# Last layer's experts: products of 512 columns for two experts and one sequence

### What does this kernel compute?

```python
def _L3_ffn_ref(hidden_states, Wg, We, be):
    B, S, H = hidden_states.shape
    T = B * S
    x = hidden_states.reshape(T, H)
    probs = jax.nn.softmax(x @ Wg, axis=-1)
    top_vals, top_idx = jax.lax.top_k(probs, TOP_K)       # TOP_K = 2
    gates = top_vals / jnp.sum(top_vals, axis=-1, keepdims=True)
    expert_out = jnp.einsum('th,ehd->etd', x, We) + be[:, None, :]
    tok = jnp.arange(T)[:, None]
    sel = expert_out[top_idx, tok, :]
    out = jnp.sum(gates[..., None] * sel, axis=1)
    return out.reshape(B, S, H)
...
x = x + jnp.tanh(g_ffn[3]) * _L3_ffn_ref(_layernorm(x, axis=-1), L3_ffn_Wg, L3_ffn_We, L3_ffn_be)
```

### What does the change do?

Two neighbouring experts are multiplied at once for one sequence: 512 columns, one bank. The order of the banks alternates between VectorE's and ScalarE's. GpSimd keeps the sums of the odd pairs' two experts apart, over 512 columns for each sequence, and adds them to each other after the last pair.

```diff
@@ -262,7 +262,7 @@
         turn = lg = ln = gates = split = []
     if phase == 5:
         return ([("coef",), ("u",)] + turn + [("tt",)] + ln[0:2] + lg + ln[2:3] + [("bl", 0), ("bl", 1)] + gates + split)
-    ex = [("exs" if e % 2 else "ex", e, half) for e in range(E3) for half in range(2)]
+    ex = [("exs" if p % 2 else "ex", p, b) for q in (0, 2) for b in range(GB) for p in (q, q + 1)]
     extra = {2: [("gt",)], 1: turn, 3: lg, 4: gates[0:1], 5: gates[1:2], 6: gates[2:3], 8: ln[0:1], 10: ln[1:2], 12: ln[2:3]}
     order = [("coef",)]
     for n, e in enumerate(ex):
@@ -533,8 +533,8 @@
         kact = work_k[:, 1024:1024 + KT * GT].rearrange("p (k n) -> p k n", k=KT)
         rgate = region["probT"][:, 0:GB * D].rearrange("p (b f) -> p b f", b=GB)
 
-        side = work_k[:, 1024:2048].rearrange("p (b f) -> p b f", b=GB)
-        scaled_out = work_k[:, 2048:3072].rearrange("p (h b f) -> p h b f", h=2, b=2)
+        side = work_k[:, 1024:3072].rearrange("p (e b f) -> p e b f", e=2, b=GB)
+        scaled_out = work_k[:, 3072:4096].rearrange("p (s e f) -> p s e f", s=2, e=2)
         rv = region["probT"][:, GB * D:2 * GB * D].rearrange("p (b f) -> p b f", b=GB)
         low = work_q[:, 0:GB * P].rearrange("p (b f) -> p b f", b=GB)
         lowT = work_k[:, 0:GT]
@@ -826,12 +826,12 @@
 
             def add_aside(st, stage, at, buf, room, added):
 
-                e, half = at
-                if e > 1:
-                    two = slice(2 * half, 2 * half + 2)
+                p, b = at
+                if p > 1:
+                    pool.wait_ge(a_done, st.a(stage, p, b) + 1)
+                    pool.tensor_tensor(buf[:, :, b, :], buf[:, :, b, :], room[:, b % 2], ALU.add)
                     pool.drain()
-                    pool.wait_ge(a_done, st.a(stage, e, half) + 1)
-                    pool.tensor_tensor(buf[:, two, :], buf[:, two, :], room[:, half], ALU.add).then_inc(added, 1)
+                    pool.tensor_tensor(buf[:, 0, b, :], buf[:, 0, b, :], buf[:, 1, b, :], ALU.add).then_inc(added, 1)
 
             def pool_split(st, stage, at):
 
@@ -1360,13 +1360,12 @@
                         mm.then_inc(d_full, st.d_inc(*key))
                     elif stage in ("ex", "exs"):
 
-                        e, half = at
+                        p, b = at
                         bank = open_d(st, *key) if stage == "ex" else open_a(st, *key)
-                        for b in range(2):
-                            n = slice((2 * half + b) * P, (2 * half + b + 1) * P)
-                            mm = product3(bank[:, b * D:(b + 1) * D],
-                                          [((xhi[:, kt, n], xlo[:, kt, n]), [w[:, kt, e, :] for w in we3_parts])
-                                           for kt in range(KT)])
+                        n = slice(b * P, (b + 1) * P)
+                        mm = product3(bank[:, :].rearrange("p (e f) -> p e f", e=2),
+                                      [((xhi[:, kt, n], xlo[:, kt, n]), [w[:, kt, 2 * p:2 * p + 2, :] for w in we3_parts])
+                                       for kt in range(KT)])
                         if stage == "ex":
                             mm.then_inc(d_full, st.d_inc(*key))
                         else:
@@ -1515,7 +1514,7 @@
                     elif stage == "split":
 
                         if ph in (5, 7):
-                            act.wait_ge(d_full, st.d(*(("bl", 1) if ph == 5 else ("ex", E3 - 2, 1))) + 1)
+                            act.wait_ge(d_full, st.d(*(("bl", 1) if ph == 5 else ("ex", 2, 3))) + 1)
                         act.wait_ge(a_done, st.a("xt", 1, 1) + 1)
                         act.activation(xcur if st.following == 5 else xhi, xnT[:, :, :], ACT.Copy).then_inc(x_hi, 1)
                     elif stage == "hi":
@@ -1538,16 +1537,15 @@
                         ins = act.activation(lowT, bank[:, :], ACT.Copy)
                     elif stage == "exs":
 
-                        e, half = at
-                        if (e, half) == (1, 0):
+                        p, b = at
+                        if (p, b) == (1, 0):
                             act.wait_ge(coef_ready, st.i + 1)
-                        if e > 3:
-
-                            act.wait_ge(side_ready, st.i * (E3 - 2) + e - 5 + half + 1)
-                        dst = side[:, 2 * half:2 * half + 2, :] if e == 1 else scaled_out[:, half]
-                        for b in range(2):
-                            ins = act.activation(dst[:, b, :], bank[:, b * D:(b + 1) * D], ACT.Copy,
-                                                 scale=coef[:, 2 * half + b, e:e + 1])
+                        if p == 3 and b > 1:
+
+                            act.wait_ge(side_ready, st.i * GB + b - 1)
+                        for e in range(2):
+                            ins = act.activation(side[:, e, b, :] if p == 1 else scaled_out[:, b % 2, e, :],
+                                                 bank[:, e * D:(e + 1) * D], ACT.Copy, scale=coef[:, b, 2 * p + e:2 * p + e + 1])
                     elif stage == "gt":
                         ins = act.activation(gateT, bank[0:E3, :], ACT.Copy)
                     elif stage == "ct":
@@ -2040,22 +2038,24 @@
                             ALU.mult, ALU.add).then_inc(d_done, st.d_inc(*key))
                     elif stage == "ex":
 
-                        e, half = at
-                        if e > 0:
-                            dve.wait_ge(d_done, st.d("ex", e - 2, half) + 1)
-                        for b in range(2):
-                            xb = x[:, i, 2 * half + b, :]
-                            ins = stt(xb, bank[:, b * D:(b + 1) * D], coef[:, 2 * half + b, e:e + 1], xb, ALU.mult, ALU.add)
+                        p, b = at
+                        if p > 0:
+                            dve.wait_ge(d_done, st.d("ex", 0, b) + 1)
+                        for e in range(2):
+                            xb = x[:, i, b, :]
+                            if e > 0:
+                                dve.drain()
+                            ins = stt(xb, bank[:, e * D:(e + 1) * D], coef[:, b, 2 * p + e:2 * p + e + 1], xb, ALU.mult, ALU.add)
                         ins.then_inc(d_done, st.d_inc(*key))
                     elif stage == "side":
 
                         dve.drain()
-                        dve.wait_ge(side_ready, (i + 1) * (E3 - 2))
-                        tt(x[:, i], x[:, i], side, ALU.add)
+                        dve.wait_ge(side_ready, (i + 1) * GB)
+                        tt(x[:, i], x[:, i], side[:, 0], ALU.add)
                     elif stage == "be":
                         half, = at
                         two = slice(2 * half, 2 * half + 2)
-                        dve.wait_ge(d_done, st.d("ex", E3 - 2, half) + 1)
+                        dve.wait_ge(d_done, st.d("ex", 2, 2 * half + 1) + 1)
                         ins = tt(x[:, i, two, :], x[:, i, two, :], bank[:, :].rearrange("p (b f) -> p b f", b=2), ALU.add)
                         ins.then_inc(d_done, st.d_inc(*key))
                 if ph == phases - 1:
```

### What did one profiled run look like?

One profiled execution on the slowest core, in us unless ns is written; L12 is line 12 of the kernel. 1 busy time (PEld: TensorE's weight loads), 2 busy tenths in 40 slices (PEclk: granted clock), 3 DMA queues, 4 the chain that ended last, 5 costly groups with the idle time before them and its releaser, 6 DMA issues.

```text
span 1519.6 us, 28792 instructions
## 1 busy us (share of the span) xinstructions
PE 1331.2 (88%) x11554; PEld 1118.1 (74%) x11554; DVE 907.8 (60%) x2028; ACT 584.2 (38%) x1064; POOL 469.2 (31%) x549
## 2 busy tenths in 40 slices
PE   5899999999698999999786786689988799988997
PEld 4677787877587888888665563468877677767997
DVE  5864728366567675766467756855656355544774
ACT  3261534426343233332365441135552265542232
POOL 0260524417374323333334443201110221110332
PEclk9999999999898999999788877799998899996998
DMA  5100000010310212121500000000000000000000
GB/s 201 56 2 1 15 1 15 2 58 33 112 56 31 82 42 79 48 71 42 174 2 2 2 2 1 0 2 30 16 16 1 1 16 16 16 2 1 15 15 28
DMA packets 20452, 49.47 MB, mean 33 GB/s; under 512 B 4760, under 2 KB 11680, under 8 KB 19040
## 3 DMA queue, kind: packets, MB, share of 16 engines
q1 hardware_dynamic: 20320, 47.64, 9.1%
HBM read 45.40 MB, written 2.23 MB: 31 GB/s over the span
## 4 chain that ended last, share of the span: by engine, by line
PE 60%; DVE 15%; issue 11%; ACT 5%; POOLq 4%; POOL 3%; DVEq 2%; DMA 0%; ACTq 0%
PE d_bank L974 12%; PE a_bank L974 9%; PE s_pair L974 9%; PE t_pair L974 4%; PE t_pair L1138 3%; PE t_pair L1254 2%; PE s_pair L1254 2%; PE s_pair L1094 2%; PE d_bank L1094 2%; POOLq L932 2%; PE s_pair L1130 2%; PE a_bank L1185 2%; DVE xn L1715 2%; PE t_pair L1170 1%; PE t_pair L1157 1%
## 5 line engine op out<-in xcount | busy, mean ns | idle before, releaser
L1792 DVE TENSOR_REDUCE cmxs<-s_pair 128x8 f32<-128x1024 f32 x96 | 117.1, 1220 | 70.4 <-PE s_pair L1130 69.3
L1138 PE MATMUL t_pair<-work_q,work_k 32*128 32x128 f32 x1536 | 151.6, 315 | 0.0
L1130 PE MATMUL s_pair<-work_k,work_q 32*128 32x256 f32 x768 | 115.8, 421 | 31.7 <-DVE cmxs L1792 15.8
L1138 PEld LDWEIGHTS t_pair<-work_q,work_k 32*128 32x128 f32 x1536 | 127.3, 203 | 2.3
L846 POOL TENSOR_TENSOR work_k_r<-work_k,work_k_r 128x512 fp32r<-128x512 f32 x56 | 73.8, 1317 | 155.9 <-ACT work_k_r L1525 155.9
L1130 PEld LDWEIGHTS s_pair<-work_k,work_q 32*128 32x128 f32 x768 | 75.3, 200 | 47.4 <-DVE cmxs L1792 23.1
L825 POOL TENSOR_TENSOR rstds<-nv,minus_half 128x4 f32<-128x4 f32 x30 | 32.6, 1086 | 249.6 <-DVE nv L1699 249.5
L875 POOL TENSOR_TENSOR prob<-prob,rden 128x512 f32<-128x512 f32 x64 | 66.5, 1040 | 97.0 <-DVE rden L1809 96.4
L1525 ACT ACTIVATE work_k_r<-work_k 128x512 fp32r<-128x512 f32 x56 | 35.4, 632 | 144.1 <-DVE work_k L1902 125.1
L1135 PE MATMUL t_pair<-c_hi 12*128 12x128 bf16 x768 | 89.0, 228 | 2.0 <-ACT c_hi L1449 1.8
L910 POOL TENSOR_TENSOR c_hi<-cmxs,ones 128x16 bf16<-128x16 f32 x48 | 10.8, 225 | 218.3 <-DVE cmxs L1792 218.0
(11 more groups left out here) (548 smaller groups left out, 4262.6 us busy)
## 6 DMA issues: line engine op xcount, KB each, us to landing
x_hi<-coef_rows SPq DMA_DIRECT2D x16, 512.0 KB, 3.6
c_hi<-coef_rows SPq DMA_DIRECT2D x16, 512.0 KB, 3.8
ctxT<-in_ctxT SPq DMA_DIRECT2D x12, 512.0 KB, 3.5
w_ffn<-in_w SPq DMA_DIRECT2D x3, 1024.0 KB, 7.0
w_ffn<-in_w SPq DMA_DIRECT2D x1, 2304.0 KB, 8.4
work_v<-in_ctx SPq DMA_DIRECT2D x4, 512.0 KB, 3.8
w_ffn<-in_we SPq DMA_DIRECT2D x1, 2048.0 KB
out<-x SPq DMA_DIRECT2D x4, 512.0 KB, 3.1
```

What stands on the lines that cost most here:

```text
L1130: mm_s = pe.matmul(s_pair[:, e, f * 256:(f + 1) * 256].rearrange("p (e k) -> p e k", e=2), qT[strip(r), f, seq], kTm[strip(r), f, :, seq], ...
L1138: mm_t = pe.matmul(t_pair[:, e, m * P:(m + 1) * P], kTm[strip(r), f, m % 2, seq_t], qT[strip(r), f, seq_t], start=False, stop=True)
L1792: dve.tensor_reduce(cmxs[:, j // 2 % 2, 2 * (j % 2):2 * (j % 2) + 2, :], s_pair[:, :, :].rearrange("p e (m k) -> p e m k", m=4), AX.X, ALU.max
```

### How long did it take before?

| | before |
|---|---|
| median of the timed runs | 1518.9 us |
| the profiled execution's own time | 1521.27 us |
| its span | 1519.6 us |
| TensorE matmul busy | 1331.2 us (88%) |
| TensorE weight load busy | 1118.1 us (74%) |
| VectorE busy | 907.8 us (60%) |
| ScalarE busy | 584.2 us (38%) |
| GpSimd busy | 469.2 us (31%) |
| mean granted TensorE clock | 0.923 |
| chain of waits, by engine | PE 60%, DVE 15%, issue 11%, ACT 5%, POOLq 4%, POOL 3% |

### What happened to the run time?

Change in run time: +0.29%.

Over 20 runs each the changed kernel took 1525.61 us (1520.0 to 1531.8) and the kernel before 1521.08 us (1516.24 to 1526.41): ratio 1.0029, 95% interval [1.0017, 1.0042], 4.5 us slower by the medians.

What follows compares the result with a forecast made beforehand. In the last layer's expert products TensorE bounds each group and VectorE's queue the start of the next. 1518.9 + 2.4 (three boundaries) - 0.5 (last group) gave about 1520.8 us, range 1516 to 1526.

Steps and rivals of the forecast that it cites:

- +2.4 us for three boundaries: Last layer's expert products, boundaries between groups: VectorE's +1.0 us less TensorE's 0.2 us, net +0.8 us each.
- Six pairs at 0.16 us more: VectorE between logits and next input: dependent, drained additions take 1.04 us a pair instead of 0.88, +1.0 us a boundary.
- What GpSimd does in that stretch: No term there; only at the kernel's end, GpSimd's additions take about 2.1 us instead of 1.27, giving back 0.3 to 0.5.
- 9 ns saved by each wide product: TensorE, last layer's expert products: 227 ns against 236 a narrow pair, 0.9 us a group; about 0.2 counts in groups 0 to 2.
- The last group nets -0.5 us: Last group: TensorE's whole 0.9 us saving counts, GpSimd's longer final additions give back 0.3 to 0.5 us.
- The way to the other side: VectorE's queue runs earlier, drains hide behind waits for TensorE, four groups keep 0.9 us: 1515.5 us; faster by over 0.3%: 0.12.

### Why the prediction came out as it did

The forecast was 1520.8 us, 1.9 us above the median then at hand, within 1516 to 1526, with slower the likelier side. The time was 1525.6 us, 0.4 us inside that range, and the rise 4.5 us, with interval 0.17 to 0.42%. The frame held, but the landing is in part the width of the range: the rise was over twice the 1.9 us forecast, and 2.2 us of the distance come from the base, as the median before was 1521.08 us over 20 runs and 1518.9 us over the three at hand. In the last phase the forecast had +2.4 us for three boundaries and -0.5 us for the last group; the traces show +4.0 and +1.5 us.

**The main cause.** VectorE's stretch, from its first read of the gates' logits to the low part of the next group's input, got longer, 62.45 to 66.13 us over three groups, and TensorE waits for its end at each boundary (at the third for the addition of the biases right behind it). In it the two additions of a bank to x, now dependent and with a drain between (VectorE's next operation waits until the one before has finished), cost 1.04 us a pair instead of 0.88, 3.0 us over 18 pairs. With only that drain put into the kernel before, the kernel took 1524.95 us, ratio 1.0028 against the change's 1.0029. With the drains taken out of the changed kernel by a second sum that is left out of the result, it took 1517.5 us, 8.1 us less, and its three stretches 60.66 us, less than before the change. What the drains cost beyond their own 3.0 us shows in the layer norm in the same stretch (15.08 us with that drain put into the kernel before, 12.94 us without) and in the last group (28.59 us against 27.44).

**Six pairs at 0.16 us more, +1.0 us for each of three boundaries: right.** All additions of the three stretches took 15.61 us before and 18.63 us after.

**What GpSimd does in that stretch: left out.** The forecast used GpSimd at the very end only. GpSimd's additions left the ranking (-4.2 us on VectorE) and the low part (-0.75 us) and fell on the layer norm (+5.2 us): net +0.2 us in this accounting. But the account hides the coupling: a delay by the drains puts the norm under more of these additions. Without the drains, with GpSimd's additions as late as in the changed kernel, the norm took 13.38 us, against 12.94 us before the change. So removing the drains shortened the norm by 4.8 us, with GpSimd's work unchanged; moving the additions behind the first odd pair of experts, with the drains kept, shortened it by 12.0 us and the kernel by 9.5 us. In the kernel before, late additions alone gave ratio 1.0033, and drains and late additions together 1.0044, not the sum 1.0061.

**9 ns saved by each wide product, 0.9 us a group, of which 0.2 us count ahead of the logits: mis-sized.** The rate of 227 ns was read from another layer. Here it is 233 ns against 236 ns for two narrow ones, 0.3 us a group. From TensorE's restart to the next logits three groups took 33.38 us before and 33.72 us after, where the forecast had 0.6 us less. With all products narrow again in the changed kernel the last phase took 129.9 us against 129.6.

**The last group nets -0.5 us: wrong in sign, and the step that failed.** From its first product to the last addition it took 28.92 us against 27.44, +1.48. Behind its pause TensorE ran at 1.2 GHz for about 6 us instead of 3, so that the first 18 wide products took 7.00 us where the 36 narrow ones took 5.74 (+1.26); GpSimd's second addition at the end left VectorE waiting 0.48 us (+0.39 from the biases' products to the last addition, within the 0.3 to 0.5 us forecast); the rest, 78 wide products at 2.4 GHz, was 0.17 us shorter. The forecast took all of TensorE's products at the full clock and had no term for a change in the time at the low one. How long the low clock, 1.2 GHz, lasts was not simply a matter of the pause: 3 us behind 2.27 us idle, 6 us behind 3.42 us, but also 6 us behind 2.15 us in the kernel with the second sum. What sets it stays open.

**The way to the other side, drains hidden behind waits for TensorE and 0.9 us kept in all four groups: did not happen.** VectorE's waits in the stretches stayed about as long, 4.8 us before and 4.9 us after. Four times 0.9 us off 1518.9 us is also 1515.3 us and not the 1515.5 us given for it.

What the new order of banks does by itself was not tried. The kernel before with both drains and late additions lies at 1.0030 to 1.0058 of the time before and the changed kernel at 1.0017 to 1.0042: the intervals overlap, but that kernel puts more of GpSimd's additions under the norm, so an effect of the order of a microsecond or two stays open. The order does not bring the loss: without the drains, with the new order, the wide products and the late additions, the ratio was 0.9977.

### What carries over to other kernels?

Before widening a matmul, compare start to start the rate of two narrow ones with a wide one in the same place: here there was 1% to gain. Then look at what the new layout of a bank does to its readers: two results for one destination make a dependent pair where there were two independent operations, and if that engine's queue sets the next start, the drain is paid there, here with more behind it, as it pushed later steps under another engine's work. And on a stretch that VectorE sets, look at which GpSimd additions lie under it: moving them was worth more here, 9.5 us in a kernel that left the last odd pair's share out of the result, than the 4.5 us that the change cost.

### What did the runs show of the hardware?

- What a GpSimd addition of two SBUF inputs (128x512 or 128x256, f32) does to VectorE depends on VectorE's operation. With two SBUF inputs, 4 elements a partition took 0.16 us alone and up to 1.18 us under one, ending 0.01 to 0.03 us behind it; four normalisations of 256 (one SBUF tensor, scalars by partition) took 1.38 us alone and 2.3 to 4.5 us under several. Not slowed in the same stretches: the additions from PSUM to SBUF with a scalar (0.88 or 1.04 us a pair), the ranking's reduction (0.42 us) and the norm's statistics (1.40 us).
- TensorE worked at 1.2 GHz behind pauses as short as 1.2 us (1.21 us, behind eight small products over 8 rows, in the kernel with GpSimd's additions behind the first odd pair), and was back at 2.4 GHz after some 3 to 6 us of dense products. At 1.2 GHz a wide product took 427 ns and two narrow ones 427 ns, so the width gained nothing there.
